# Relational graph convolution on one core: count matrices over 6 nodes at a time, more dense tiles, one-hots in batches of 5

### What does this kernel compute?

```python
def _rgcn_layer(x, W, self_w, b, src, dst, edge_type, num_nodes):
    xW = jnp.einsum('ni,rio->rno', x, W)          # 2500 nodes, 256 features, 8 relations
    msg = xW[edge_type, src]                      # 80000 edges
    agg = jax.ops.segment_sum(msg, dst, num_segments=num_nodes)
    return agg + x @ self_w + b
h = jax.nn.relu(_rgcn_layer(x, W1, self_w1, b1, src, dst, edge_type, N_NODES))
out = _rgcn_layer(h, W2, self_w2, b2, src, dst, edge_type, N_NODES)
return _layernorm(x + out)
```

### What was edited?

- Windows of 6 nodes (48 columns) in place of 12. 36 windows hold 155 hot tiles in layer 1, 44 windows hold 170 in layer 2. 470 and 455 tiles stay cold, of 504 before. The 15 more tiles of layer 2 are built in its own first slots.
- Four windows make a quad: the dense units still have 192 columns, but there are 9 quads in layer 1 and 11 in layer 2, of 5 pairs before.
- A build is 2 bf16 matmuls of 481 columns on 961 step positions; windows alternate between banks 4, 5 and banks 6, 7 and between two `later` buffers.
- One-hots are made 5 tiles at a time (one operation of 128x480), up to 10 tiles deep; spots 4 at a time.
- `RING` is 10, the loop's body 20 tiles (11 iterations in each layer), `MIXED` is 250 and 235.
- ACT packs the first half of the next block as soon as PE has finished with the present block's first half (`halved`).
- Before the first tile: base offsets are spread over partitions by matmuls of ones with a diagonal in place of a way through DRAM; `sums` is cleared in other shares; the tables for the last tiles are computed behind the first tiles.

```diff
-    RING = 12
-    BODY = 4 * RING
-    LOAD = 1
-    OH = 4
-    AHEAD = 2
-    PIECES = 6
+    RING = 10
+    BODY = 2 * RING
+    LOAD = 2
+    BATCH = 5
+    SPOTS = 4
+    PIECES = 5
...
-    SIZES = [38, 16, 12, 11, 9, 8, 8, 7, 6, 6]
-    GROUPS = [8, 9, 0, 1, 2, 3, 4, 5, 6, 7]
-    MIXED = [264, 168]
+    SIZES = [29, 11, 9, 7, 6, 6, 5, 5, 4, 4, 4, 4, 4] + [3] * 11 + [2] * 19 + [1]
+    CW = 6 * R
+    QUAD = 4
+    ORDER = [[8, 0, 1, 2, 3, 4, 5, 6, 7], [9, 10, 0, 1, 2, 3, 4, 5, 6, 7, 8]]
+    MIXED = [250, 235]
...
-    LENGTHS = [24, 86, 43, 37, 35, 20]
+    LENGTHS = [11, 49, 27, 24, 23, 22, 22, 20, 20, 16]
...
-    unit_slot[1] = [18 + u * 3 // 5 for u in range(PAIRS * UNITS)]
+    for p in range(QUADS[0] + 1):
+        if p < QUADS[0]:
+            many = ends[QUAD * p + 3] - (ends[QUAD * p - 1] if p else 0)
+            build_slot += [at + i * (LENGTHS[p] - 4) // many for i in range(many)]
+        if p:
+            unit_slot[0] += [at + u * (LENGTHS[p] - 3) // UNITS for u in range(UNITS)]
+        at += LENGTHS[p]
+    build_slot += [2 + b for b in range(MOST - HOT[0])]
+    unit_slot[1] = [20 + p * 37 // 2 + u * 16 // UNITS for p in range(QUADS[1]) for u in range(UNITS)]
...
-            CUTS = [0, 0, 4, 8, 12, 15, 16]
+            CUTS = [0, 2, 6, 10, 14, 16]
...
+                    if (h, r) == (0, R - 1):
+                        mm.then_inc(halved, 1)
...
-                    if opens and n:
-                        pe.wait_ge(evacuated, CHUNKS * (n - 1) + i + 1)
-                    mm = pe.matmul(turned[i][:, 0:CC + 1], spot[:, b % PR, :], step[b % TR][:, i * CC:(i + 1) * CC + 1],
-                                   start=opens, stop=closes)
+                    if opens and n >= 2:
+                        pe.wait_ge(evacuated, CHUNKS * (n - 2) + i + 1)
+                    mm = pe.matmul(build_bank[n % 2 * CHUNKS + i][:, 0:CC + 1], spot[:, spot_of[b], :],
+                                   step[b % TR][:, i * CC:(i + 1) * CC + 1], start=opens, stop=closes)
...
+            for a, z in ((1, KEPT), (KEPT, NT - 1)):
+                with act.Fori(a, z) as n:
+                    await_sums(0, n)
+                    await_halved(0, n)
+                    pack(n, 0)
+                    relu(n - 1)
+                    pack(n, 1)
+                    copy_own(0, n)
...
-            def make_onehot(oh, key):
-                return dve.tensor_scalar(onehot[:, oh, :], ps_iota[:, 0:COLS], key, None, ALU.is_equal)
+            def make_onehots(buf, o):
+                return dve.tensor_tensor(onehot[:, o:o + BATCH, :],
+                                         ps_iota[:, None, 0:COLS].broadcast_to((P, BATCH, COLS)),
+                                         key_now[:, buf, o:o + BATCH][:, :, None].broadcast_to((P, BATCH, COLS)),
+                                         ALU.is_equal)
...
+            def add_quad(layer, p, adds):
+                w = QUAD * ORDER[layer][p]
+                dve.reg_load(hot_at, window_row[0:1, w:w + QUAD])
+                dve.wait_ge(densed, layer * QUADS[0] + p + 1)
+                dve.wait_ge(added, adds)
+                for g in range(QUAD):
+                    count = QUAD * (layer * QUADS[0] + p) + g
+                    if count:
+                        dve.wait_ge(hot_added, count)
+                    part = sums[:, :, bass.ds(dve.snap(hot_at[g], min_val=0, max_val=LIM), CW)]
+                    dve.tensor_tensor(part, part, ps_dense[:, :, g, :], ALU.add).then_inc(hot_added, 1)
```

More of the change, by code:

```diff
@@ L74, in gnn_resnorm @@
+    assert all(a % BATCH == 0 and a + n * BODY == c for a, n, c in zip(MIXED, LOOPS, COLD))
+    LENGTHS = [11, 49, 27, 24, 23, 22, 22, 20, 20, 16]
     FIRST = 3
-    tile_of = [STARTS[g] + i for g in GROUPS for i in range(SIZES[g])]
-    ends = [sum(SIZES[g] for g in GROUPS[:n + 1]) for n in range(len(GROUPS))]
+    windows = [QUAD * q + i for q in ORDER[0] + ORDER[1][:EXTRA] for i in range(QUAD)]
+    tile_of = [STARTS[w] + i for w in windows for i in range(SIZES[w])]
+    ends = [sum(SIZES[w] for w in windows[:n + 1]) for n in range(len(windows))]
@@ L77, in gnn_resnorm @@
+    window_of = [n for n, w in enumerate(windows) for _ in range(SIZES[w])]
     build_slot, unit_slot = [], [[], []]
     at = FIRST
[L79 to L94, removed]
@@ L98, in gnn_resnorm @@
                 for layer in range(2)]
[L99 to L102, removed]
+    evac_at = [[[(n, i) for n in range(len(windows)) for i in range(CHUNKS)
+                 if late[ends[n] - 1] == layer and build_slot[ends[n] - 1] + 1 + i == slot]
+                for slot in range(MIXED[layer])] for layer in range(2)]
@@ L729, in _, with steps @@
-            other = OVL + (1 - (PAIRS - 1) % 2) * 2 * STEPS
-            clear_tail(1, other, other + 2 * STEPS)
+                    if n >= 2:
+                        act.wait_ge(evacuated, CHUNKS * (n - 2) + i + 1)
+                    act.activation(later[n % 2][:, i * CC:(i + 1) * CC], build_bank[n % 2 * CHUNKS + i][:, 1:CC + 1],
+                                   ACT.Copy, scale=0.5).then_inc(shifted, 1)
+            def steps(layer):
+                act.wait_ge(s_count_to, layer + 1)
+                first, stop = layer * HOT[0], HOT[layer]
+                for b in range(first, stop):
+                    step_tile(b)
+                    for n in range(len(windows)):
+                        if late[ends[n] - 1] == layer and min(ends[n] + 1, stop - 1) == b:
+                            shift_window(n)
@@ L819, in stage, with runs @@
[L819 to L822 removed]
+            dve.memset(sums[:, 0, CLEAR_POOL:OVL], 0.0).then_inc(cleared_dve, 1)
+            def stage(table, now, layer, ring, buf):
+                return dve.tensor_copy(now[:, buf, :], table[:, bass.ds(ring * RING + HOT[layer], RING)])
+            def runs():
+                a = 0
+                while a < len(SIZES):
+                    z = a
+                    while z < len(SIZES) and SIZES[z] == SIZES[a]:
+                        z += 1
+                    yield a, z, offset_all[:, STARTS[a]:STARTS[a] + (z - a) * SIZES[a]].rearrange("p (w n) -> p w n", w=z - a)
+                    a = z
@@ new lines, in _ @@
+                    dve.wait_ge(keyed, STAGED[layer])
+                    dve.wait_ge(multiplied, M0 + T0)
+                    for ring in range(2):
+                        stage(src_col, src_now, layer, ring, ring).then_inc(staged, 1)
+                        stage(key_col, key_now, layer, ring, ring).then_inc(keyed, 1)
+                dve.wait_ge(keyed, STAGED[layer] + 1)
+                make_onehots(0, 0).then_inc(hot, BATCH)
+                if layer == 0:
+                    hot_tables()
```

777 lines of the change are left out of this document (426 added, 351 removed).

### What did one profiled run look like?

How to read it: one execution, slowest core, us unless ns; L and a number is a source line. 1 busy time by engine, 2 the same in 40 slices (tenths; PEclk the granted TensorE clock), 3 DMA queues, 4 the chain that set the end, 5 groups by cost and what they waited for, 6 DMA issues and landing times.

```text
span 1344.1 us, 27497 instructions
## 1 busy us (share of the span) xinstructions
PE 1183.9 (88%) x6968; PEld 1020.3 (76%) x6969; DVE 745.0 (55%) x2437; ACT 498.1 (37%) x434; POOL 966.8 (72%) x1030
## 2 busy tenths in 40 slices
PE   3899899998898989898969988889998899888998
PEld 2677687888787878787758888878787777777876
DVE  5777666776554544444625555554556555555553
ACT  5999987864343423231220000212322211131314
POOL 6777777777777767675637777777777777777774
PEclk9999999998898989898977899959999888888989
DMA  7733535445443334343357555334443433343434
GB/s 267 247 106 106 165 107 166 148 122 168 118 121 116 117 96 120 97 121 92 113 193 227 164 165 172 107 106 118 124 121 113 115 113 113 113 121 113 119 112 126
DMA packets 74205, 180.26 MB, mean 134 GB/s; under 512 B 17455, under 2 KB 39565, under 8 KB 72836
## 3 DMA queue, kind: packets, MB, share of 16 engines
q0 software_dynamic: 48384, 132.19, 33.2%
q1 hardware_dynamic: 25732, 47.07, 10.4%
HBM read 160.75 MB, written 14.95 MB: 131 GB/s over the span
## 4 chain that ended last, share of the span: by engine, by line
PE 67%; issue 6%; DVE 4%; ACT 4%; DVEq 3%; DMA 2%; ACTq 1%; POOL 0%; POOLq 0%
PE bank L527 27%; PE bank L516 22%; PE bank L555 9%; ACT packed L645 3%; PE bank L489 3%; PE bank L540 2%; DMA rows<-hidden,src_now 2%; PE bank L493 2%; DVEq L919 2%; DVE sums L884 2%; DVE onehot L880 1%; PE bank L620 1%; PE bank L496 1%; ACTq L640 1%; PE bank L483 0%
## 5 line engine op out<-in xcount | busy, mean ns | idle before, releaser
L527 PE MATMUL bank<-onehot,rows 128*128 128x96 f32 x4032 | 626.4, 292 | 99.7 <-DVE onehot L880 55.5
L527 PEld LDWEIGHTS bank<-onehot,rows 128*128 128x128 f32 x4032 | 586.5, 206 | 164.1 <-DVE onehot L880 92.8
L398 POOL DMA_INDIRECT rows<-in_x_dram,src_now x504 | 477.3, 947 | 185.7 <-issue 106.3
L884 DVE TENSOR_TENSOR sums<-sums,bank 128x192 f32 x1028 | 363.0, 353 | 440.0 <-PE bank L527 425.7
L398 POOL DMA_INDIRECT rows<-hidden,src_now x504 | 476.6, 946 | 176.0 <-issue 97.5
L880 DVE TENSOR_SCALAR onehot<-bank,key_now 128x96 f32<-128x96 f32 x1012 | 319.7, 316 | 123.5 <-issue 41.5
L516 PE MATMUL bank<-weights,packed 128*125 128x256 f32 x1216 | 319.6, 403 | 18.2 <-ACT packed L645 18.1
L516 PEld LDWEIGHTS bank<-weights,packed 128*125 128x125 f32 x1216 | 226.8, 199 | 50.6 <-ACT packed L645 21.9
L704 ACT ACTIVATE sums<-sums,hot_step 128x1921 bf16<-128x1921 int16 x121 | 218.8, 1904 | 16.6 <-DVE hot_step L867 8.9
L555 PE MATMUL bank<-sums 128*128 128x192 f32 (+1 forms) x800 | 190.8, 348 | 10.2 <-DVE sums L884 8.2
L645 ACT ACTIVATE packed<-sums 128x1000 f32 (+1 forms) x76 | 148.9, 2007 | 127.4 <-DVE sums L884 87.6
(11 more groups left out here) (77 smaller groups left out, 259.6 us busy)
## 6 DMA issues: line engine op xcount, KB each, us to landing
pair_dram<-sums SPq DMA_DIRECT2D x5, 1920.0 KB, 7.4
sums<-pair_dram SPq DMA_DIRECT2D x5, 1920.0 KB, 8.2
rows<-in_x_dram,src_now POOLq DMA_INDIRECT x504
rows<-hidden,src_now POOLq DMA_INDIRECT x504
weights<-in_L_gnn_W_dram SPq DMA_DIRECT2D x16, 256.0 KB
sums<-sums SPq DMA_DIRECT2D x4, 850.0 KB, 7.1
own<-in_x_dram SPq DMA_DIRECT2D x20, 125.0 KB
hidden<-result SPq DMA_DIRECT2D x20, 125.0 KB
```

What stands on the lines that cost most here:

```text
L398: return pool.indirect_dma_start(out=rows[:, buf, :], out_offset=None, in_=table, in_offset=bass.IndirectOffsetOnAxis(ap=index, axis=0))
L527: mm = pe.matmul(to[:, h, :], rows[:, buf, h * P:(h + 1) * P], onehot[:, oh, :], start=True, stop=True)
L884: return dve.tensor_tensor(part, part, to, ALU.add)
```

### What were the times without the change?

| | |
|---|---|
| median of 3 runs | 1347.88 us (1347.08 to 1348.89) |
| profiled execution, whole | 1346.2 us |
| its span in the trace | 1344.1 us |
| mean granted clock of TensorE | 0.922 of 2.4 GHz |
| PE / POOL / DVE / ACT busy | 88% / 72% / 55% / 37% |

### What was expected?

GpSimd's gathers, 1.25 us apart, were taken to set the pace, with PE bounding one stretch. Start, four stretches with their losses, the gap between layers and the end summed to 1263 us, plus 2: 1265 us; 8-in-10 range 1225 to 1305.

### Faster or slower?

New time over old: 0.9657, so faster.

The changed kernel takes 1301.8 us (median of 4 runs, 1299.0 to 1306.5) against 1348.4 us (1347.1 to 1350.1): 0.9657 of the time before, 95% interval 0.9623 to 0.9691. It is faster by 3.4%. The forecast was 1265 us, so the direction held and the range held the time, but only 47 of the forecast 83 us came, and 1302 lies in the stretch that I had given to rival 2. The profiled execution was the slowest of the four: 1306.5 us for a span of 1304.7.

What follows compares the result with a forecast made beforehand.

Steps and rivals of the forecast that it cites:

- rival 2: All four stretches: PE is the bound throughout, quad ends stall it, clock falls; 1285 to 1314 us; chance 0.24 with rival 3.
- the mixed part of layer 1: First 250 gathers of layer 1: PE 98% loaded, a loss of 11 us over POOL's pace, bounds 0 and 25.
- PE's work: Layer 1, mixed: cold tiles and builds at 0.41 us each, dense units at 0.34, 274 us against POOL's 278.8.
- The clock: Lower TensorE clock behind quad ends: nothing charged in layer 1's mixed part, 1.5 us an end in layer 2's.
- The stops: Layer 1, mixed: PE idle at nine quad ends while DVE makes adds, 2.0 us each, 18 us in all.
- The start: Beginning of layer 1: first gather at 11 us, and a few us of loss included in the mixed part's 11.
- The buffers: 10 row buffers let PE fall behind unpunished by 5.5 us, taken off the losses of the stretches.
- The parts of the ring: Layer 1 loop, from 15.77 us: two tiles fewer take 0.82, packing wait 1.05, batched one-hots 0.4, giving 13.5.
- The returns: Both loops, 10 returns a layer: costed at nothing, hidden by covering tiles and pieces up to about 4 us.
- Rival 4: Both loops: each of 20 returns costs 5.0 us uncovered, 100 us, giving 1365; chance 0.05, milder forms 0.03.
- Rival 1: All stretches: POOL's gather pace holds everywhere, PE keeps up; 1215 + 2 to 1235 us; chance 0.18.
- Rival 3: Loops: 10 buffers too few, PE waits for landing rows, some 1 us a ring, 1300; chance 0.24 with rival 2.

Runs made afterwards that it cites:

- Experiment 3: Changed kernel plus three useless matmuls in each of the three slots behind eight quad ends of layer 1, filling PE's idle time: 1293.3 us, ratio 0.9571.
- late packing: Changed kernel with only the early packing undone: ScalarE packs both halves of a block behind its other work on the block before: 1372.9 us, ratio 1.016.
- held loads: Changed kernel with the loads of x for the dense units held until the copies clearing the sums have landed: 1304.9 us, ratio 0.967.
- experiment 4: Kernel before the change with its loop body halved from 48 tiles to 24, nothing else: 1326.4 us, ratio 0.9832.

### Why was the prediction right, and where it failed?

**The step that failed is the mixed part of layer 1**: "with a few us for the start I take 11 (bounds 0 and 25)". It is 54, beyond even the bound, and over twice the 25 us a layer that the forecast itself named as the sign of being wrong. The terms of that sum, one by one, from the first stretch row (230 gathers, 331.4 us, 44 over their pace, and 10 more before 45 us):

- *PE's work.* By the forecast's prices 230 x 0.41 + 147 x 0.41 + 360 x 0.34 = 277 us. Measured busy are 300.7. Of the 46 us at the lower clock PE was busy in 40 (its nine stretches, one of them and their sum, are below), and these are worth 20 at the full one; 280.7 are left. The prices of the earlier trace rows were right to 4 us, and PE is 98% loaded before it waits at all.
- *The clock: forecast 0, measured some 20 us.* I took its 0.98 in the earlier trace rows over, though I had counted that PE would now stand at nine ends; and I charged 1.5 us an end for it in layer 2, by the earlier trace rows. In layer 1 the dips were dearer: 20 us for nine ends, where the mixed part of layer 2 had 29.9 us of busy time at the lower clock, worth 15, for eleven. That two stops instead of one make them dearer is argued, not shown. Experiment 3 leaves 11.6 of the 40 us at the lower clock; that is worth 14 us, of which its fillers take 4.
- *The stops: forecast 2.0 us each, 18 in all; measured 30.7 us of idle PE.* The earlier trace rows come from layer 2, where no builds are made and no store runs beside the adds. Behind the quad's adds DVE has in layer 1 a register load that the store slows, and the one-hots of up to four builds. I named the queue behind the adds as the cold tiles' adds alone.
- *The start: forecast a few us, measured 10.* The clearing copies land late. I had looked for the first gather (11 forecast, 10.0 measured) and not for the first add, on which the 13th gather already depends.
- *The buffers: forecast 5.5 us given back, measured none.* From 45 us to the end of the mixed part PE waited for cold adds and for the builds' steps and never for landing rows, so it was behind POOL all the time, and its stops went into the stretch in full. That buffers swallow a delay once, and that the start had used them, is argued; no run had more of them. The loops were entered with PE behind as well: 15 rings of 13.23 us lose 11 us on POOL's 12.5, and the loop of layer 1 lost 12.6; 15 of 13.67 lose 17.6, and that of layer 2 lost 17.7. The 5.5 us that I let off each loop never came, and that the rings were shorter than forecast made up for it.

12.7 of stops, 20 of clock, 7 of start and 5.5 of buffers are 45, less 2 because the pace leaves 6.8 us over 280.7 and I had counted 4.8: the 43 that are missing.

The stretch at the lower clock behind the quad's end at 280 us (of its 6.90 us PE is busy in 5.03), and the sum of all nine between 45 and 376.4:

```profile
283.20:290.10 6.90, 5.03 (x20) 4.61 (x19) 2.39 (x8) 0.00 (x0) 1.99 (x3) 0.51 0.74 290
sum 45.40, PE 39.91 PEld 36.26 DVE 15.69 ACT 8.13 POOL 19.50; mean PE 4.43 PEld 4.03 DVE 1.74 ACT 0.90 POOL 2.17
```

PE's waits from 45 to 376 us, all of them:

```profile
PE bank L576 <- DVE sums L996: 29.5, 24, 2.5
PE bank L588 <- ACT sums L773: 1.8, 3, 1.0
```

**What held.** POOL's gathers still take 946 ns with 0.30 us between. Rings with a block: forecast 13.5 and 13.8, measured 13.23 and, in layer 2, 13.67. The loops' losses were 12.6 and 17.7 us over the pace, forecast 10 and 14. The mixed part of layer 2: 12 over the pace, forecast 13, with PE idle for 24.5 us (forecast 11 x 2.1) and dips worth 15 (forecast 11 x 1.5), so there both were priced rightly. That the total came within 1 us is partly luck: in the traces of five experiments that leave this part alone it took 298.8 to 304.2 us in place of 305.9. The mixed part of layer 1 has no such doubt: with late packing and with held loads, which hardly touch it, it took 368.2 and 367.9 in place of 366.5. Start and ends of the layers moved by less than 4 us.

**The parts of the ring** can now be checked against late packing. From 15.77 us two tiles and the batches of one-hots were to take 0.82 + 0.4 and took 15.77 - 14.74 = 1.03. Packing was to take 1.05 and took 14.74 - 13.23 = 1.51. In layer 2, with rings of 16.08, 15.48 and 13.67, the two parts are 0.60 and 1.81. The sum was right since one was too large and the other too small. What I missed was the weight of that step: its two lines carry more than the whole gain.

**The returns** were costed at nothing, by the earlier trace rows against the earlier trace rows. In the changed kernel's loop of layer 1, DVE's longest wait of that kind is this:

```profile
DVE onehot L989 <- issue: 13.7, 28, 1.1
```

The 1.1 us are at 384.9, where the loop is entered and PE waited 3.0 us for the one-hots, its one such wait in this loop; behind it these waits are 0.54 at most, and in the loop of layer 2 1.0. No return costs 4.6 us any more, and experiment 4 gives the reason with all else equal. Rival 4 is refuted. The Trainium skill ("Runtime: NRT & Kernel Launch", Instruction fetch mechanics) has a taken branch stall if its target lies outside a window of two pages. The runs agree with it as a statement on short bodies: 24 tiles (half of 364 instructions) and 20 new ones (121) return with waits of at most 1.0 us. Why the body of 364 cost 4.2 to 4.9 us in layer 1 and 0.5 at most in layer 2 stays open.

**The rivals.** Rival 1 (POOL's pace everywhere) is refuted. Rival 2's number came, 1285 to 1314, and its mechanism, "quad ends stall PE for 3 or 4 us each and the clock falls behind each", is what the timeline shows in layer 1 (3.5 us at 280 us); it did not hold in layer 2, where the stop is one. I gave it too small a chance because I weighed it as one case for all stretches. Rival 3 (too few buffers) is refuted for the loops: in that of layer 1 PE's waits for landing rows come to 1.3 us in all (in that of layer 2 to 1.6):

```profile
PE bank L576 <- DMA rows<-in_x_dram,src_now: 1.3, 3, 0.6
```

Left unmeasured is what the alternating banks alone are worth: with 98% of work on PE, a build that had to wait for an evacuation should have shown at once, and no run took them away.

### What carries over to other kernels?

A change that takes work from the engine that sets the pace and gives it to one that had 10% of slack moves the bound. From then on every stop of the second engine counts in full, and the forecast has to list all that is queued between its last and its next instruction, in the very stretch where it will happen. A stop's price has a second part, the slower clock behind it; where a row shows this in one stretch, charge it in all stretches that stop for as long. And ask of each edit what the others are worth without it: here fewer gathers paid only because the first half of a block is packed early.

### What did the runs show of the hardware?

- A load of DVE's registers from SBUF takes 0.52 us. While a 1.9 MB store from SBUF to memory is in flight, it takes up to 2.4 us; without the stores, none of 115 took over 0.54.
- Clearing SBUF by copies from SBUF is slow: four copies of 1 MB took 12.9 us (median) from issue to landing, with the DMA engines busy for 0.99 of the time from 5 to 28 us at 317 GB/s in all. Holding back the loads of x lowered this to 0.86 and 270 GB/s and didn't bring the copies in earlier.
- Adding 72 useless matmuls to the busiest engine made the kernel 8.5 us faster, since it kept the granted clock of a stretch at 0.98 in place of 0.93.
- A loop's return cost DVE 4.2 to 4.9 us for a body of 364 instructions in one loop, and it waited for at most 0.5 us in another loop with a body of the same length; at half that length the 4 us were gone in the first loop too.
